# Macaron block of FFN, Mamba mixer and FFN on one core: mixer units of 256, 512, 512, 512, 256 tokens, ten FFN slots, reordered first loads and a seven-bank first slot

## The chip, the cores and the metric

One core of one Trainium2 chip. The time is device microseconds of one execution. The kernel before took 645.14 us, the median of three runs (640.37 to 645.53).

## What is computed

The input is 2 sequences of 1024 tokens with 128 features, so 2048 tokens. Everything is in f32.

```python
def ffn(x):                         # 8 experts, the best 2 per token, hidden size 512
    w = softmax(x @ Wg + bg); top_w, top_idx = top_k(w, 2)
    cw = top_w / (top_w.sum() + 1e-8)            # spread to [tokens, 8]
    out = sum(cw[:, e:e+1] * (gelu(x @ W1[e] + b1[e]) @ W2[e] + b2[e]) for e in range(8))
    return layernorm(out) * gamma + beta

def mamba(x):                       # inner size 256, 16 states, 4 taps
    x, z = split(x @ in_proj_w); x = silu(causal_conv4(x) + conv_b)
    dt_low, B, C = split(x @ x_proj_w); dt = softplus(dt_low @ dt_proj_w + dt_bias)
    h[t] = exp(dt[t] * A) * h[t-1] + dt[t] * B[t] * x[t];  y[t] = h[t] . C[t]
    return ((y + D_param * x) * silu(z)) @ out_proj_w

x = x + 0.5 * ffn(layernorm(x)); x = x + mamba(layernorm(x)); x = x + 0.5 * ffn(layernorm(x))
```

All eight experts are computed for all tokens, and the routing weights, mostly zero, are multiplied in.

## The kernel before

**Units and slots.** The tokens are cut into five mixer units (`UNITS`, line 38: sequence, first tile, number of 128 token tiles): 256, 256, 512, 512 and 512 tokens. FFN work is cut into nine slots (`SLOTS`, line 40; the first number tells which of the two FFNs): slots 0 to 4 are the first FFN of units 0 to 4, slot 5 is the second FFN of units 0 and 1 together, slots 6 to 8 that of units 2 to 4. Slots 0 and 1 have 256 tokens, the others 512.

**An FFN slot.** A slot has 16 ticks of 4 steps. Four ticks are a round of two experts: eight W1 results (`w1`, line 1157: three matmuls of a split f32r product, lines 1141 to 1143), a GELU of each on ACT (`gelu`, line 943), eight W2 products (`w2_`, line 1169; each f32 matmul shows as two in the profile), a gate on DVE that adds b2 and multiplies by the routing weights (`gate`, line 742), and an add on POOL (`add_expert`, line 595). Results pass through three PSUM banks (`work`, `WB = 3`); `bank_free` (line 1145) makes PE wait until the GELU or gate of the use three before has read the bank:

```python
prior = use - WB
...
if i < RE * M:
    pe.wait_ge(gelu_done, NB1 * k + RE * M * j + i + 1)
else:
    pe.wait_ge(gate_done, E * k + RE * j + i - RE * M + 1)
```

Ahead of a slot stand the norm of its tokens (`pre_norm`, `pre_rstd`, `pre_apply`), the turn of x on PE (`turn_x`), the split into high and low parts (`x_high` on ACT, `pre_split` on DVE), the router (`logits`, `route_top`, `softmax_exp`, `route_rest`), and the routing weights' way through DRAM: `cw_copy` on ACT, then on SP `store_gates` and four `spread` loads that broadcast two experts each (`SPREAD_AT` says at which ticks). After a slot stand the turn of the sum (`turn_out`), its norm (`out_norm`), `out_apply`, and the affine with the residual (`out_affine`).

**The mixer.** A unit's front (`FRONT`: norm, input projections with the taps, SiLU, x_proj, dt) runs beside a slot. Its recurrence is 16 pairs, one per state (`pair` on DVE: two products, two scans and one product, lines 801 to 822; `pair1` and `pair2` on POOL; `decays` on ACT; `load_bc` on SP). Its output projection (`out_proj`, `m_add`) ends it. The state goes from a unit to the next one of the same sequence in `carry`.

**What sets the order.** Each engine runs its own program in order, and all five are written out from the same tables: `PAIR_TICKS` (at which ticks of a slot pairs stand), `PRE_AT`, `OUT_AT`, `FRONT_AT`, `AFTER_AT` (the slot, and the step of each part), `GATE_AT`, and `GAP`, the slots whose preparation can't be laid beside the slot before, so that it stands between them (0, 7 and 8). A table says where an instruction stands in its engine's queue; when it runs, semaphores decide.

**The start.** SP issues the first x, seven small loads (b1, three mixer vectors, b2, bg, Wg, lines 416 to 422), then the weights in the order W1 of experts 0 to 3, W2 of 0 and 1, W1 of 4 to 7, W2 of 2 and 3; after the first `spread` comes `load_rest` (line 439) with thirteen more. DVE waits for all seven small loads and splits Wg before the first norm (lines 847 to 849). PE first turns the small vectors into columns (line 1285). In slot 0, step 31 (`SETUP_AT`), DVE and ACT set up the mixer's weights, and the norms of units 1 to 4 stand at tick 6 (`FIRST_NORMS`).

**The end.** Slot 8 is unit 4's second FFN. Its preparation waits for unit 4's mixer. In the tail the sum of the eight experts is complete after POOL's last add; it is turned, normed, applied, and half of the affine runs on POOL, half on DVE (`last_affine`).

## Time and profile before

| what | us |
|---|---|
| median of three runs | 645.14 |
| the profiled run's own time | 644.12 |
| span of its profile | 642.3 |
| first W1 matmul of slot 0 | 14.42 |
| first W1 matmul of slots 1, 2, 7, 8 | 54.16, 107.50, 506.08, 576.07 |
| granted TensorE clock, mean | 0.924 |

Durations and idle times come from the one profiled execution. In a row of the timeline the bracket names the idle time ahead of the instruction and what ended it. A matmul's duration overlaps the next one's, so the pace of PE is read from starts. A clock of 1.00 is 2.4 GHz, 0.5 is 1.2 GHz.

### The profile page before, as it was taken

Reading aid. Unit: us, or ns where it says so; the run is one execution under the profiler, and the core shown is the slowest. Engines: PE = TensorE matmul, PEld = TensorE weight load, DVE = VectorE, ACT = ScalarE, POOL = GpSimd, SP = SyncE. Lnnn points to the kernel's source line nnn. Section 1 sums busy time; section 2 is a strip of 40 time slices with the busy share of each in tenths; the row PEclk is TensorE's granted clock in tenths of the full one; section 3 lists DMA queues with packets and bytes.
Section 4 is the critical chain, followed back from the end, with each engine's and each line's share of the span. In section 5 each row is a group of like instructions: output and inputs, shape, how many; then the busy total and the mean of one; then the engine's idle time right before and its main releaser. Section 6 shows DMA issues by size and latency. Waiting matters only on the chain.

```text
span 642.3 us, 7343 instructions
## 1 busy us (share of the span) xinstructions
PE 527.1 (82%) x1903; PEld 337.9 (53%) x1903; DVE 451.0 (70%) x927; ACT 460.8 (72%) x723; POOL 409.0 (64%) x488
## 2 busy tenths in 40 slices
PE   2879868998997888895987897868987799949992
PEld 2768557555654444554544554525544555546650
DVE  3563048496986849897698999999997698942003
ACT  1547598989995898696799799858784597525630
POOL 1074016685697826989774999696999379920234
PEclk9989878999997998896998998977999599979997
DMA  7531022533351332533422434253344075002010
GB/s 215 143 114 48 11 83 45 149 71 89 69 150 49 58 115 66 164 116 88 124 70 65 151 83 131 67 163 97 106 126 120 1 196 148 1 1 82 19 45 21
DMA packets 39878, 58.75 MB, mean 91 GB/s; under 512 B 3398, under 2 KB 22532, under 8 KB 39836
## 3 DMA queue, kind: packets, MB, share of 16 engines
q1 hardware_dynamic: 39276, 58.14, 32.5%
q8 instruction: 15, 0.25, 0.2%
q14 instruction: 27, 0.22, 0.1%
q10 hardware_dynamic: 560, 0.15, 0.1%
HBM read 56.84 MB, written 1.44 MB: 91 GB/s over the span
## 4 chain that ended last, share of the span: by engine, by line
PE 30%; DVE 21%; POOL 18%; ACT 15%; issue 12%; SPq 2%; DMA 1%; DVEq 0%; POOLq 0%; ACTq 0%
PE work L1177 13%; DVE state L812 4%; DVE drive L817 4%; POOL seen_p L559 4%; POOL y_acc L576 4%; PE work L1141 4%; PE work L1142 3%; PE work L1143 3%; ACT decay L1066 3%; POOL y_acc L572 3%; ACT hid L951 2%; POOL acc L603 1%; DVE dtu L787 1%; ACT L1066 1%; POOL on L613 1%
## 5 line engine op out<-in xcount | busy, mean ns | idle before, releaser
L1177 PE MATMUL work<-hid,w 128*128 128x512 f32 (+1 forms) x576 | 237.8, 560 | 6.7 <-ACT hid L951 6.7
L951 ACT ACTIVATE hid<-work,cols 128x512 f32<-128x512 f32 (+1 forms) x288 | 176.4, 641 | 59.5 <-PE work L1143 57.4
L1177 PEld LDWEIGHTS work<-hid,w 128*128 128x128 f32 x576 | 111.4, 198 | 101.5 <-issue 81.6
L1141 PE MATMUL work<-x_hi,w_hi 128*128 128x512 f32 (+1 forms) x288 | 131.2, 456 | 31.7 <-DVE gated L747 19.7
L603 POOL TENSOR_TENSOR acc<-acc,gated 128x512 f32<-128x512 f32 (+1 forms) x54 | 65.6, 1214 | 78.5 <-DVE gated L747 76.9
L1142 PE MATMUL work<-x_lo,w_hi 128*128 128x512 f32 (+1 forms) x288 | 113.7, 395 | 0.0
L1143 PE MATMUL work<-x_hi,w_lo 128*128 128x512 f32 (+1 forms) x288 | 113.5, 394 | 0.0
L747 DVE SCALAR_TENSOR_TENSOR gated<-work,cols,cwB 128x512 f32<-128x512 f32 (+1 forms) x72 | 48.7, 686 | 81.9 <-PE work L1177 63.0
L559 POOL TENSOR_TENSOR seen_p<-state,bc 128x512 f32<-128x512 f32 (+1 forms) x79 | 83.5, 1057 | 19.8 <-DVE state L812 17.8
L1141 PEld LDWEIGHTS work<-x_hi,w_hi 128*128 128x128 f32 x288 | 59.3, 206 | 61.9 <-DVE gated L747 24.4
L572 POOL TENSOR_TENSOR y_acc<-y_acc,seen 128x512 f32<-128x512 f32 (+1 forms) x75 | 80.9, 1078 | 12.0 <-DVE seen L822 11.2
L1066 ACT ACTIVATE decay<-dt,a_neg 128x512 f32<-128x512 f32 (+1 forms) x160 | 87.5, 623 | 0.3
L576 POOL TENSOR_TENSOR y_acc<-y_acc,seen_p 128x512 f32<-128x512 f32 (+1 forms) x74 | 80.7, 1091 | 0.0
L1142 PEld LDWEIGHTS work<-x_lo,w_hi 128*128 128x128 f32 x288 | 59.9, 208 | 12.7 <-issue 5.0
L1143 PEld LDWEIGHTS work<-x_hi,w_lo 128*128 128x128 f32 x288 | 59.7, 207 | 11.3
L812 DVE TENSOR_TENSOR_SCAN state<-decay,carry,drive 128x512 f32<-128x512 f32 (+1 forms) x48 | 52.4, 1092 | 1.8 <-issue 1.8
L817 DVE TENSOR_TENSOR_SCAN drive<-decay,carry,drive 128x512 f32<-128x512 f32 (+1 forms) x48 | 52.0, 1084 | 0.0
L822 DVE TENSOR_TENSOR seen<-drive,bc 128x512 f32<-128x512 f32 (+1 forms) x80 | 46.2, 578 | 3.3
L951 ACT ACT_TABLE_LOAD x36 | 46.2, 1283 | 0.9 <-issue 0.2
L801 DVE TENSOR_TENSOR drive<-dtu,bc 128x512 f32<-128x512 f32 (+1 forms) x80 | 46.5, 582 | 0.3
L804 DVE TENSOR_TENSOR drive<-dtu,bc 128x512 f32<-128x512 f32 (+1 forms) x80 | 46.5, 582 | 0.0
L600 POOL TENSOR_TENSOR acc<-gated 128x512 f32<-128x512 f32 (+1 forms) x9 | 10.4, 1160 | 42.9 <-DVE gated L747 42.9
(147 smaller groups left out, 668.8 us busy)
## 6 DMA issues: line engine op xcount, KB each, us to landing
bc<-bc_scratch SPq DMA_DIRECT2D x48, 512.0 KB, 4.9
cwB<-gate_scratch SPq DMA_DIRECT2D x28, 512.0 KB, 4.1
bc<-bc_scratch SPq DMA_DIRECT2D x32, 256.0 KB, 4.6
decay<-in_L_ffn_W SPq DMA_DIRECT2D x8, 256.0 KB, 4.4
w<-in_L_ffn_W SPq DMA_DIRECT2D x8, 256.0 KB, 5.6
cwB<-gate_scratch SPq DMA_DIRECT2D x8, 256.0 KB, 4.9
xs<-in_L_attn_hidden_states SPq DMA_DIRECT2D x3, 256.0 KB, 5.2
bc<-in_L_attn_conv_w SPq DMA_DIRECT2D x1, 512.0 KB, 4.7
```

The source lines that it names most:

```text
L559: g.tensor_tensor(seen_p[:, 0:w], state[:, q % 2, 0:w], bc[:, q % BCR, 1, 0:w], ALU.mult).then_inc(seen_p_made, 1)
L572: g.tensor_tensor(y_acc[:, 0, 0:w], first[:, 0, 0:w], seen[:, q % 2, 0:w], ALU.add).then_inc(added0, 1)
L576: g.tensor_tensor(y_acc[:, 1, 0:w], first[:, 1, 0:w], seen_p[:, 0:w], ALU.add).then_inc(added1, 1)
L603: g.tensor_tensor(acc[:, 0:w], acc[:, 0:w], gated[:, e % 2, 0:w], ALU.add).then_inc(acc_added, 1)
L812: v.tensor_tensor_scan(state[:, q % 2, 0:w], d1, a1, first[1], ALU.mult, ALU.add).then_inc(scanned1, 1)
L817: v.tensor_tensor_scan(a0, d0, a0, first[0], ALU.mult, ALU.add).then_inc(scanned0, 1)
L951: s.activation(hid[:, e % RE * M + m, 0:w], work[use % WB][:, 0:w], ACT.Gelu, bias=b1_col[:, e * M + m:e * M + m + 1]).then_inc(gelu_done, 1)
L1066: s.activation(decay[:, i % DEC, 0:w], dt[:, u % 2, h, 0:w], ACT.Exp, scale=a_neg[:, h, n:n + 1]).then_inc(decay_made, 1)
L1141: t_.matmul(dst, hi_w, hi_x, start=True, stop=False)
L1142: t_.matmul(dst, hi_w, lo_x, start=False, stop=False)
L1143: return t_.matmul(dst, lo_w, hi_x, start=False, stop=True)
L1177: last = t_.matmul(work[use % WB][:, 0:w], w2[:, e, m, :], hid[:, e % RE * M + m, 0:w], start=m == 0, stop=m == M - 1)
```

## The change

**Units and slots.** The units become 256, 512, 512, 512 and 256 tokens: the second unit takes four tiles, and the last two tiles of sequence 0 become the last unit. The second FFN of unit 0 is a slot of its own, so there are ten slots of 256, 512, 512, 512, 256, 256, 512, 512, 512 and 256 tokens; gaps stand before slots 8 and 9. All tables are new; a line of them tells:

```diff
-UNITS = ((0, 0, 2), (0, 2, 2), (1, 0, 4), (0, 4, 4), (1, 4, 4))
-SLOTS = ((1, (0,)), (1, (1,)), (1, (2,)), (1, (3,)), (1, (4,)), (2, (0, 1)), (2, (2,)), (2, (3,)), (2, (4,)))
+UNITS = ((0, 0, 2), (0, 2, 4), (1, 0, 4), (1, 4, 4), (0, 6, 2))
+SLOTS = ((1, (0,)), (1, (1,)), (1, (2,)), (1, (3,)), (1, (4,)), (2, (0,)), (2, (1,)), (2, (2,)), (2, (3,)), (2, (4,)))
...
-GAP = {0: 0, 7: 1, 8: 0}
+GAP = {0: 0, 8: 0, 9: 0}
-FIRST_NORMS = 6
+FIRST_NORMS = {1: 7, 2: 7, 3: 12, 4: 13}
-SPREAD_AT = (2, 4, 10)
+SPREAD_AT = (2, 3, 13)
-SETUP_AT = 31
+SETUP_AT = 57
```

The pairs of slots 1 to 7 were 4, 13, 17, 12, 15, 9, 9 with one in gap 7; those of slots 1 to 8 are 4, 15, 12, 10, 6, 8, 10, 15. Unit 4's front stands in slot 6 (before: slot 5) and ends at step 1 of slot 7.

**Seven banks for the first slot.** While slot 0 runs, the four banks that the mixer will use later (`dtu`, `drive`) serve as work banks too.

```diff
+    def ring(use):
+        return use % (WB + 2 * H) if use < USES else use % WB
+    @lru_cache(None)
+    def last_in_ring(use):
+        return max((i for i in range(max(0, use - WB - 2 * H), use) if ring(i) == ring(use)), default=None)
...
+        work += dtu + drive
...
-                prior = use - WB
-                if prior < 0:
+                prior = last_in_ring(use)
+                if prior is None:
+                    if ring(use) == WB + 2 * H - 1:
+                        pe.wait_ge(cols_made, 1)
                     return
```

**First loads.** ACT issues the five vectors first; Wg and bg get a semaphore of their own; the weights come in another order, and after x_hi ACT issues eight loads. A one-element exp loads ACT's table at the start.

```diff
+            load_w1(0)
+            sp.dma_start(wg_in, Wg).then_inc(ld_wg, 16)
+            sp.dma_start(bg_sb[:, :], bg.rearrange("(a e) -> a e", a=1).to_broadcast([P, E])).then_inc(ld_wg, 16)
+            load_w1(1)
+            load_w2(0)
+            load_w2(1)
+            load_w1(2)
+            load_w1(3)
+            load_w2(4)
+            load_w2(5)
...
                     if k == 0:
+                        spread(k, 1)
                         load_rest()
...
+            s.activation(warm[:, :], sp_bias[:, 0:1], ACT.Exp)
...
             pre_apply(0)
             x_high(0)
+            for e in (2, 3):
+                act.dma_start(w2[:, e], W2[e].rearrange("(m p) d -> p m d", p=P)).then_inc(ld_w2[e], 16)
+            for e in (4, 5, 6, 7):
+                act.dma_start(w1_in[e], W1[e]).then_inc(ld_w1[e], 16)
+            for u in (1, 2):
+                act.dma_start(x_unit(u), unit_rows(hidden, u)).then_inc(ld_x[u], 16)
             softmax_exp(0)
+            act.wait_ge(cols_made, 1)
```

DVE's first instructions on data, before (`f_st` and `f_mv` are the norm of unit 0, `w_hi` and `w_lo` the split of an expert's W1, `wg_hi` and `wg_lo` that of Wg, `cols` the turned vectors, `x_lo` the low part of x):

```order
L660 CAST wg_hi<-seen 128x8
L662 TENSOR_TENSOR wg_lo<-seen,wg_hi 128x8
L666 BN_STATS f_st<-xs 128x6 x2
L670 BN_AGGR f_mv<-f_st 128x2 x2
L851 COPY cols<-bank 128x46
L660 CAST w_hi<-decay 128x512
L662 TENSOR_TENSOR w_lo<-decay,w_hi 128x512
L686 TENSOR_TENSOR x_lo<-bank,x_hi 128x256
L660 CAST w_hi<-decay 128x512
L662 TENSOR_TENSOR w_lo<-decay,w_hi 128x512
```

and after:

```order
L687 BN_STATS f_st<-xs 128x6 x2
L691 BN_AGGR f_mv<-f_st 128x2 x2
L681 CAST w_hi<-decay 128x512
L683 TENSOR_TENSOR w_lo<-decay,w_hi 128x512
L707 TENSOR_TENSOR x_lo<-bank,x_hi 128x256
L681 CAST wg_hi<-seen 128x8
L683 TENSOR_TENSOR wg_lo<-seen,wg_hi 128x8
L875 COPY cols<-drive 128x46
L681 CAST w_hi<-decay 128x512
L683 TENSOR_TENSOR w_lo<-decay,w_hi 128x512
L717 TENSOR_TENSOR lg<-bank,bg_sb 128x16
```

The norm moved ahead of Wg's split, and that split and the copy of the columns moved behind `x_lo`.

SP's queue from the first store of routing weights on, before (`gate_scratch` is their place in DRAM, `cwB` the broadcast):

```order
L451 DMA gate_scratch<-cwT 8x256
L459 DMA cwB<-gate_scratch 128x2x256
L429 DMA w2<-in_L0_ffn_W2 128x4x128 x4
L432 DMA xs<-in_L0_attn_hidden_states 128x2x128
L432 DMA xs<-in_L0_attn_hidden_states 128x4x128 x3
L443 DMA state<-in_L0_attn_in_proj_w 128x512
L444 DMA bc<-in_L0_attn_conv_w 128x1024
L445 DMA xp_sb<-in_L0_attn_x_proj_w 128x2x96
L446 DMA dtw_sb<-in_L0_attn_dt_proj_w 64x256
L447 DMA wout_sb<-in_L0_attn_out_proj_w 128x2x128
L459 DMA cwB<-gate_scratch 128x2x256 x3
```

and after:

```order
L471 DMA gate_scratch<-cwT 8x256
L479 DMA cwB<-gate_scratch 128x2x256 x2
L441 DMA w2<-in_L0_ffn_W2 128x4x128 x2
L458 DMA state<-in_L0_attn_in_proj_w 128x512
L459 DMA bc<-in_L0_attn_conv_w 128x1024
L460 DMA xp_sb<-in_L0_attn_x_proj_w 128x2x96
L461 DMA dtw_sb<-in_L0_attn_dt_proj_w 64x256
L462 DMA wout_sb<-in_L0_attn_out_proj_w 128x2x128
L463 DMA gamma_h<-in_L0_ffn_gamma 128x128
L464 DMA beta_h<-in_L0_ffn_beta 128x128
L465 DMA a_neg<-in_L0_attn_A_log 128x2x16
L467 DMA xs<-in_L0_attn_hidden_states 128x4x128
```

The second spread (of experts 2 and 3) moved ahead of all remaining loads, four of W2 became two, gamma, beta and A_log came from ACT's queue, and units 1 and 2 of x went to it.

**The last add.** In the last slot POOL no longer adds the last expert; PE turns the sum without it and adds the turned last gate in PSUM.

```diff
+                if k == K - 1:
+                    pe.wait_ge(acc_added, ADDS * k + ADDS - 1)
+                    for j in range(tiles(k)):
+                        t_.matmul(turned(k, j), acc[:, j * P:(j + 1) * P], ident[:, :], start=True, stop=False)
+                    pe.wait_ge(gate_done, E * k + E)
+                    for j in range(tiles(k)):
+                        last = t_.matmul(turned(k, j), gated[:, (E - 1) % 2, j * P:(j + 1) * P], ident[:, :],
+                                         start=False, stop=True)
```

PE's last instructions, before:

```order
L1141 MATMUL work<-x_hi,w_hi 128x512
L1142 MATMUL work<-x_lo,w_hi 128x512
L1143 MATMUL work<-x_hi,w_lo 128x512
L1177 MATMUL work<-hid,w 128x512 x8
L1217 MATMUL bank<-ident,acc 128x128 x4
```

and after:

```order
L1172 MATMUL work<-x_hi,w_hi 128x256
L1173 MATMUL work<-x_lo,w_hi 128x256
L1174 MATMUL work<-x_hi,w_lo 128x256
L1210 MATMUL work<-hid,w 128x256 x8
L1251 MATMUL dtu<-ident,acc 128x128 x2
L1254 MATMUL dtu<-ident,gated 128x128 x2
```

The W2 products have 256 columns instead of 512, and two tiles are turned in two steps where four were turned in one.

## Rows read from the trace of the kernel before

**Rows 1.** The page's first part: busy us, share of the span, instructions of each engine.

```profile
PE 527.1 (82%) x1903; PEld 337.9 (53%) x1903; DVE 451.0 (70%) x927; ACT 460.8 (72%) x723; POOL 409.0 (64%) x488
```

**Rows 2.** Windows: stretch, length; busy us of PE, PEld, DVE, ACT, POOL; clock; DMA.

```profile
14.40:54.20 39.80, 32.99 (x174) 29.48 (x174) 25.10 (x91) 22.63 (x45) 12.54 (x22) 0.96 0.40 106
54.20:107.50 53.30, 42.02 (x224) 35.13 (x223) 20.99 (x60) 39.87 (x80) 15.43 (x29) 0.87 0.19 51
107.50:173.60 66.10, 61.38 (x232) 37.58 (x231) 49.17 (x129) 60.81 (x103) 46.23 (x77) 1.00 0.36 89
345.20:427.80 82.60, 70.41 (x245) 42.03 (x243) 79.16 (x126) 66.53 (x99) 70.38 (x66) 0.96 0.42 117
427.80:506.10 78.30, 62.07 (x198) 37.76 (x197) 67.28 (x90) 55.17 (x76) 67.70 (x58) 0.85 0.37 104
107.50:560.90 453.40, 390.99 (x1298) 234.27 (x1296) 381.17 (x705) 365.48 (x546) 353.70 (x396) 0.93 0.37 101
560.90:576.10 15.20, 5.78 (x33) 5.19 (x33) 5.99 (x14) 3.53 (x6) 5.76 (x7) 0.76 0.00 1
576.10:629.00 52.90, 52.42 (x169) 31.64 (x169) 9.72 (x33) 25.25 (x39) 12.80 (x13) 0.97 0.13 46
629.00:642.30 13.30, 0.66 (x4) 0.42 (x4) 4.10 (x12) 1.51 (x4) 5.91 (x9) 0.67 0.07 20
```

**Rows 3.** PE's timeline: the first W1 matmul of slot 1's first two rounds.

```profile
54.16 0.47 PE L1141 MATMUL work<-x_hi,w_hi 128*128 128x256 f32 x1
...
61.00 0.47 PE L1141 MATMUL work<-x_hi,w_hi 128*128 128x256 f32 x1
```

**Rows 4.** The chain in order of time: start, us, work; two rounds of slot 8.

```profile
597.18 6.87 PE work L1177 x16
...
609.65 6.87 PE work L1177 x16
```

**Rows 5.** Timeline of slot 0: start us, us, engine, line, operation; idle before, releaser.

```profile
0.72 0.44 SPq L415 DMA_DIRECT2D xs<-in_L_attn_hidden_states  x1
...
3.39 0.44 SPq L422 DMA_DIRECT2D seen<-in_L_ffn_Wg  x1
...
5.80 0.17 DVE L660 CAST wg_hi<-seen 128x8 fp32r<-128x8 f32 x1 [4.78 <-DMA seen<-in_L_ffn_Wg]
...
9.27 1.28 ACT L956 ACT_TABLE_LOAD   x1 [9.27 <-POOL f_nm L546]
10.57 0.88 ACT L956 ACTIVATE xn<-xs,f_nm,f_rs 128x128 f32<-128x128 f32 x2
...
14.42 0.56 PE L1141 MATMUL work<-x_hi,w_hi 128*128 128x256 f32 x1
...
17.25 1.21 ACT L951 ACTIVATE hid<-work,cols 128x256 f32<-128x256 f32 x3
...
17.78 0.58 PE L1141 MATMUL work<-x_hi,w_hi 128*128 128x256 f32 x1 [1.08 <-ACT hid L951]
...
27.42 0.39 PE L1141 MATMUL work<-x_hi,w_hi 128*128 128x256 f32 x1 [1.40 <-DVE gated L747]
...
32.26 7.08 SPq L459 DMA_DIRECT2D cwB<-gate_scratch  x3
...
37.30 0.23 ACT L1113 ACTIVATE a_neg<-a_neg 128x32 f32<-128x32 f32 x1 [5.01 <-DMA wout_sb<-in_L_attn_out_proj_w]
```

**Rows 6.** Groups by form, ACT and DVE: count, busy us, mean ns, idle before.

```profile
L951 ACT ACTIVATE hid<-work,cols 128x512 f32<-128x512 f32 x224 | 149.0, 689 | 46.8 <-PE work L1143 45.0
L951 ACT ACTIVATE hid<-work,cols 128x256 f32<-128x256 f32 x64 | 27.4, 472 | 12.7 <-PE work L1143 12.5
L822 DVE TENSOR_TENSOR seen<-drive,bc 128x256 f32<-128x256 f32 x32 | 13.2, 413 | 0.0
L812 DVE TENSOR_TENSOR_SCAN state<-decay,carry,drive 128x256 f32<-128x256 f32 x16 | 11.8, 735 | 0.0
```

**Rows 7.** Timeline of the tail: POOL's last add of an expert.

```profile
629.85 1.26 POOL L603 TENSOR_TENSOR acc<-acc,gated 128x512 f32<-128x512 f32 x1 [0.42 <-DVE gated L747]
```

More of the change, by code:

```diff
@@ L102, in wait @@
+AFTER = ("proj", "m_add")
+AFTER_AT = {0: (2, (55, 60)),
+            1: (4, (26, 26)),
+            2: (6, (26, 30)),
+            3: (7, (63, 63))}
+GATE_AT = {0: (18, 18),
+           1: (11, 12),
+           2: (13, 14),
+           3: (14, 17),
+           4: (11, 16),
+           5: (16, 16),
+           6: (15, 16),
+           7: (12, 20),
+           8: (16, 20),
+           9: (19, 33)}
 def wait(eng, sem, value):
@@ L283, in macaron @@
         sp_bias = sb("sp_bias", [P, 3])
+        warm = sb("warm", [P, 1])
         sp_r = sb("sp_r", [P, H, UT])
@@ L642, in _ @@
                         adds(k, step)
-                        if k == 0 and step == M * FIRST_NORMS:
-                            for i in range(1, K):
-                                if not second(i):
-                                    pre_rstd(i)
+                        for i, tick in FIRST_NORMS.items():
+                            if (k, step) == (0, M * tick):
+                                pre_rstd(i)
                         for u, _ in front_steps(k, step, ("rstd",)):
@@ L751, in out_norm @@
                 dve.wait_ge(out_turned, k + 1)
-                ln_stats(lambda j: bank[:, j * D:(j + 1) * D], 0, tiles(k), o_st, o_mv, o_stat, o_moment, k)
+                ln_stats(lambda j: turned(k, j), 0, tiles(k), o_st, o_mv, o_stat, o_moment, k)
             def front(u, step):
@@ L911, in _ @@
                         gates(k, step)
-                        if k == 0 and step == M * FIRST_NORMS:
-                            for i in range(1, K):
-                                if not second(i):
-                                    pre_norm(i)
+                        for i, tick in FIRST_NORMS.items():
+                            if (k, step) == (0, M * tick):
+                                pre_norm(i)
                         if k == 0 and step == SETUP_AT:
@@ L950, in gelu @@
                     wait(act, work_full, prior + 1)
-                s.activation(hid[:, e % RE * M + m, 0:w], work[use % WB][:, 0:w], ACT.Gelu,
+                s.activation(hid[:, e % RE * M + m, 0:w], work[ring(use)][:, 0:w], ACT.Gelu,
                              bias=b1_col[:, e * M + m:e * M + m + 1]).then_inc(gelu_done, 1)
@@ L987, in out_apply @@
                     act.wait_ge(ffn_added, k)
-                ln_apply(lambda j: bank[:, j * D:(j + 1) * D], tiles(k), on, o_rs, o_nm, applied_o)
+                ln_apply(lambda j: turned(k, j), tiles(k), on, o_rs, o_nm, applied_o)
             def x_half(u, h):
@@ L1165, in w1 @@
                 cut = slice(m * P, (m + 1) * P)
-                three(work[use % WB][:, 0:w], w1_hi[:, e, cut], w1_lo[:, e, cut],
+                three(work[ring(use)][:, 0:w], w1_hi[:, e, cut], w1_lo[:, e, cut],
                       x_hi[:, k % 2, 0:w], x_lo[:, k % 2, 0:w]).then_inc(work_full, 1)
@@ L1176, in w2_ @@
                 pe.wait_ge(gelu_done, NB1 * k + e * M + m + 1)
-                last = t_.matmul(work[use % WB][:, 0:w], w2[:, e, m, :], hid[:, e % RE * M + m, 0:w],
+                last = t_.matmul(work[ring(use)][:, 0:w], w2[:, e, m, :], hid[:, e % RE * M + m, 0:w],
                                  start=m == 0, stop=m == M - 1)
@@ L1180, in w2_ @@
                     last.then_inc(work_full, 1)
-            read = [cols_made, 1]
+            read = [ident_made, 1]
             def bank_use(reader, value):
```

120 lines of the change are left out of this document (52 added, 68 removed), and 32 rows, old and new, of tables (FRONT_AT, PAIR_TICKS, PRE_AT).

## Prediction

> **What bounds the kernel now.** I read the page's busy shares first, then the trace cut at the first W1 matmul of each FFN slot, then the timeline at both ends. Over the span no engine is full: PE 82%, ACT 72%, DVE 70%, POOL 64% [rows 1]. But the stretches differ, and each has to be read by itself [rows 2]:
>
> - 0 to 14.4 us: loads and the first norm, hardly any matmuls.
> - Slot 0 (256 tokens) takes 39.8 us and slot 1 (256) 53.3. One round (two experts, a quarter of a slot) of 256 tokens took 6.84 us where nothing was in its way, 54.16 to 61.00 [rows 3], so four are 27.4: the two slots spend 12 and 26 us on waits and on what stands beside the experts.
> - Slots 2 to 7 take 453.4 us, with PE busy 391.0, DVE 381.2, ACT 365.5, POOL 353.7. Four engines at 78 to 86%, coupled by queues that run in order: a balanced stretch with no single bound.
> - From 560.9 the mixer is over, and nothing covers the last chain: 15.2 us in which PE mostly waits for the last unit's projection, norm and logits, 52.9 us of slot 8 with DVE busy 9.7, and 13.3 us of tail. Together 81.4 us.
>
> So the ends cost what their chains contain, and the middle what four engines let through. A round of 512 took 12.47 us, 597.18 to 609.65 [rows 4]: cutting a slot in two costs PE little, 2 x 6.84 against 12.47.
>
> **The change part by part.**
>
> *Start.* Before, DVE's first work on loaded data is the split of Wg at 5.80 us, behind loads of which Wg's was issued at 3.39; only then comes the norm of unit 0, ACT's table load at 9.27, and the first W1 matmul at 14.42 [rows 5]. After, the norm waits for its own load alone. It was issued at 0.72; with the 2.4 us that Wg's load took from issue to use it lands at 3.1, and the norm starts 2.7 us earlier. The table load, 1.28 us, is done ahead of the norm's result by the warm-up. Against that, the Wg split and the copy of the columns now stand between the x_lo split and the logits: three instructions of 0.17, 0.5 us. 14.4 - 2.7 - 1.3 + 0.5 = 10.9, so **-3.5** (bounds -2 and -5).
>
> Eight loads move into ACT's queue ahead of the first exp, and what is queued behind them is that exp, a table load and the first GELU. An issue took 0.44 us on SP [rows 5]: ACT is held for 3.5 us, and the first GELU starts near 14 instead of 17.25. With seven banks PE makes seven results before it needs one back, so nothing stops behind it. The Trainium skill, DMA: Bandwidth & Descriptors, "Issuing engines are not separate DMA queues", says that loads started by two engines run on the same DMA engines and that only the starting engine's time is saved. I book no bandwidth anywhere, so by that rule the sum stays.
>
> *Slot 0.* Three waits go: PE stood 1.1 us for a bank at 17.78, 1.4 us at 27.42 for a gate that waited for its routing weights, and ACT 5.0 us at 37.30 for the mixer's loads, with PE behind it [rows 5]. Seven banks take the first away; the second spread of routing weights, issued at 32.26 behind the whole list of remaining loads, now stands directly behind the first spread; the set-up moves from step 31 to 57, when its loads have long landed. It adds 1.3 us, as slot 0 now prepares 512 tokens instead of 256 for the next slot. 39.8 - 7.5 + 1.3 = 33.6: **-6.2** (bounds -1, if other waits take their place, and -12.4, four clean rounds). Slot 1 starts at 44.5 instead of 54.2.
>
> *Slot 1* becomes 512 tokens with the front of unit 0 (256) and four pairs of 256. The nearest stretch is slot 2 of before: 512 tokens, a front of 256, thirteen such pairs, 66.1 us with PE busy 61.4 [rows 2]. With nine pairs fewer I take PE's 61; bounds 58 and 66. Against 53.3: **+7.7**.
>
> *Slots 2 to 8* carry what slots 2 to 7 carried: 3072 tokens, 76 pairs, fronts of 512, 512, 512 and 256. New is what two narrow slots cost over one wide one: 64 GELUs of 472 ns for 32 of 689, 8.2 us [rows 6], and, by the order of both programs, eleven more table loads of 1283 ns, 14.1 us. So ACT would be busy 365.5 + 22.3 = 388, still under PE's 391. If all of it is hidden it costs 0, if none, +22. ACT was idle a fifth of the stretch; I take a quarter, **+6**. The tables are redrawn at the same time and could fit better by 12 or worse by 25: PE's share of this stretch, 86%, would be 89 or 82; slot 6 alone had 79 [rows 2].
>
> The Trainium skill, ScalarE: Activation LUTs, "What ACT_TABLE_LOAD costs", adds a drain of about 1380 ns to each 1283. The trace does not show it: the load at 9.27 ended at 10.55, and the next ACTIVATE began at 10.57 [rows 5]. By the page the eleven would cost ACT 29 us, and by the same quarter the sum would be 4 us more.
>
> *The end.* The gap of 15.2 us works on four tiles, and now on two: 7.6 if all of it halves, 15.2 if nothing does; I take 11, near the middle. Slot 9 is four rounds of 6.84, and 2 for its first matmuls at the lower clock, as slot 8 took 52.9 against four rounds of 12.47: 29.4. In the tail POOL's last add, 1.26 us at 629.85 [rows 7], becomes two matmuls for each of two tiles, and norm, apply and affine work on half the tiles: between 6.7 and 13.3, and as the final store with its landing doesn't halve, 9. 49.4 against 81.4: **-32** (bounds -25 and -38).
>
> Sum: -3.5 - 6.2 + 7.7 + 6 - 32 = -28; 642.3 - 28 = 614.3, and with the 1.8 us that the profiled run of 644.12 has around its span, 616. That run stands 1.0 us under the median of 645.14; I leave it there.
>
> **The rivals.**
>
> 1. *The middle gets better*: -12 instead of +6, 598. For it: DVE has no more to do than before, and slot 5 of before, 82.6 us with DVE busy 79 [rows 2], is relieved, as its fifteen pairs of 512 are spread over other slots. Against it: ACT's 22 us.
> 2. *ACT becomes the bound of the middle.* At its share of before (365.5 of 453.4, 81%) 388 us need 481, +28 instead of +6: 638. For it: slot 2 of the new order has fifteen table loads and 32 GELUs, 41 us [rows 6], beside some thirty decays and the whole front of unit 1. Against it: ACT's idle time was waiting for PE's results, not lack of room.
> 3. *Unit 4's pairs run behind slot 8 instead of beside it* (slower). Fifteen of its sixteen pairs are placed in slot 8, their decays in ACT's queue between that slot's GELUs. A 256 pair takes DVE 2.7 us, three products of 0.41 and two scans of 0.73 [rows 6]: fifteen are 40 us. If they stand uncovered in the last gap: 656. It decides from a first pair of unit 4 later than slot 8's last round. Against it: the front of unit 4 ends one step into slot 7, and its first pair is placed at the last tick of slot 7, nearly a slot of slack.
> 4. *No change.* Slots 4 and 5 both fall to latency chains, as slot 1 of before did, 53.3 us with PE busy 42.0 [rows 2]. Each runs a whole front or a whole second FFN in 256 tokens of matmuls; slot 4 has ten pairs of 512 to hide in as well. 25 us more in the middle and only 1 saved in slot 0: 616 + 25 + 5 = 646.
>
> **How the numbers follow.** A measurement of this kernel tells about 1% from no change: 638.7 to 651.6. Chances: forecast (605 to 627) 0.50, rival 1 (590 to 605) 0.18, rival 2 (627 to 639) 0.18, rival 4 (639 to 651) 0.08, rival 3 0.06. Faster is the first three with a little of rival 4's near edge, 0.88; the same 0.06; slower, rival 3, 0.06. All likely cases have one sign, so the range runs from rival 1's time to short of rival 2's: 597 to 635.
>
> **What would show it.** Right: first W1 matmul near 11, slot 1 near 44, slots 2 to 8 at 445 to 470 us with ACT busy near 388, the last W2 matmul of slot 8 at 560 to 570, and then under 50 us. Wrong: ACT held for longer than 5 us by its load issues; PE waiting for banks in slot 0; DVE still scanning after slot 8's last W2 matmul; a last stretch of 55 us or more.

## The result and the profile after

The changed kernel takes 645.88 us (median of 20 runs, 643.62 to 647.32); the kernel before, run on the same chip, 640.65 us (20 runs, 638.50 to 645.59). The ratio is 1.006, with a 95% interval of 1.0039 to 1.008: half a per cent slower, inside the 1% that the prediction calls no change, where 616 us were forecast. The profiled run of before stands 3.5 us above that median, so the spans differ by less, 643.1 against 642.3; the terms below are made against the spans, as the sum was.

| part | before | after | forecast | measured |
|---|---|---|---|---|
| start, to the first W1 | 14.42 | 10.54 | -3.5 | -3.9 |
| slot 0 | 39.74 | 31.15 | -6.2 | -8.6 |
| slot 1 | 53.34 | 65.78 | +7.7 | +12.4 |
| slots 2 to 8 for slots 2 to 7 | 453.4 | 485.9 | +6 | **+32.5** |
| last gap, slot and tail | 81.4 | 49.7 | -32 | -31.7 |
| span | 642.3 | 643.1 | -28 | +0.8 |

The start came out a little better than forecast, the end as forecast, and the middle took all of it back. The page's first part, after, answers to [rows 1]:

```profile
PE 531.0 (83%) x2069; PEld 360.9 (56%) x2069; DVE 452.6 (70%) x954; ACT 479.3 (75%) x769; POOL 413.7 (64%) x505
```

ACT gained 18.5 us of work, POOL 4.7, PE 3.9, DVE 1.6. So the 32 us are not the added work of any one engine. The windows of the changed kernel, one for each slot from slot 0 on, with the gaps ahead of slots 8 and 9 and the tail (columns as in [rows 2]: stretch, length; busy us of PE, PEld, DVE, ACT, POOL; clock; DMA share, GB/s):

```profile
10.54:41.69 31.15, 30.32 (x184) 27.73 (x184) 21.86 (x86) 21.82 (x48) 10.02 (x20) 1.00 0.58 172
41.69:107.47 65.78, 60.70 (x220) 38.00 (x219) 24.68 (x51) 48.42 (x81) 24.09 (x33) 0.95 0.20 60
107.47:194.22 86.75, 71.39 (x237) 42.08 (x235) 63.95 (x149) 72.75 (x109) 57.30 (x83) 0.94 0.29 90
194.22:284.45 90.23, 71.56 (x223) 41.87 (x221) 73.33 (x136) 67.01 (x95) 62.07 (x67) 0.92 0.32 88
284.45:359.23 74.78, 53.03 (x233) 42.17 (x231) 58.94 (x102) 61.96 (x97) 59.16 (x66) 0.79 0.33 93
359.23:399.27 40.04, 33.07 (x187) 29.39 (x185) 38.42 (x85) 34.05 (x62) 29.57 (x39) 0.91 0.32 93
399.27:464.44 65.17, 61.16 (x236) 38.12 (x235) 48.63 (x84) 55.39 (x84) 50.98 (x52) 1.00 0.33 100
464.44:525.43 60.99, 54.16 (x172) 31.82 (x171) 53.59 (x76) 49.03 (x72) 51.97 (x44) 0.97 0.41 117
525.43:539.77 14.34, 5.50 (x33) 4.91 (x32) 5.59 (x16) 3.15 (x7) 6.17 (x9) 0.72 0.00 1
539.77:593.36 53.59, 53.59 (x169) 32.34 (x169) 46.45 (x110) 43.06 (x69) 42.55 (x56) 0.95 0.44 104
593.36:602.78 9.42, 3.15 (x18) 2.56 (x17) 3.25 (x9) 2.54 (x4) 4.04 (x7) 0.67 0.00 0
602.78:634.30 31.52, 29.97 (x169) 27.36 (x170) 7.66 (x33) 16.55 (x39) 9.89 (x13) 0.88 0.13 42
634.30:643.10 8.80, 1.16 (x9) 0.78 (x7) 2.44 (x8) 0.81 (x2) 2.85 (x7) 0.68 0.06 17
```

And three windows of the kernel before that stand beside those of [rows 2]: its slots 3, 4 and 7.

```profile
173.60:257.10 83.50, 71.95 (x238) 42.47 (x236) 62.75 (x151) 68.81 (x106) 56.56 (x86) 0.94 0.32 90
257.10:345.20 88.10, 71.72 (x229) 42.69 (x228) 73.84 (x133) 71.70 (x103) 69.35 (x76) 0.90 0.36 102
506.10:560.90 54.80, 53.46 (x169) 31.74 (x169) 48.98 (x79) 42.46 (x61) 43.47 (x37) 0.96 0.37 102
```

To find the place, set each slot of after beside the slot of before with the same FFN tokens and the same width of mixer front beside them:

| FFN tokens, front | before | after | difference |
|---|---|---|---|
| 512, front of 512 | slot 3: 83.5 | slot 2: 86.8 | +3.2 |
| 512, front of 512 | slot 4: 88.1 | slot 3: 90.2 | +2.1 |
| 512, front of 512; after: 256 with it, 256 without | slot 5: 82.6 | slots 4 and 5: 74.8 + 40.0 | **+32.2** |
| 512, front of 256 | slot 2: 66.1 | slot 6: 65.2 | -0.9 |
| 512, no front, with the gap behind | slot 6: 78.3 | slot 7: 61.0 + 14.3 | -3.0 |
| 512, no front | slot 7: 54.8 | slot 8: 53.6 | -1.2 |

Five of the six rows agree within 3.2 us, about as much as the profiled run of before stands above its median, though the slots hold from 8 to 17 pairs of the recurrence each. The whole loss is in one place: where a wide slot became two narrow ones. That row is not like for like in its other work: DVE is busy 97.4 us in slots 4 and 5 together and ACT 96.0, where the wide slot had 79.2 and 66.5 [rows 2]. Experiments 4 and 5 take this up.

### The profile page after: what moved, and what is told of

Read it like the earlier page. It is cut to its first block, busy times and chain, and to the rows that moved or that the text cites. A ratio compares the mean times of both kernels' runs of the same rounds, so it can differ in the third digit from the quotient of the medians.

```text
span 643.1 us, 7811 instructions
## 1 busy us (share of the span) xinstructions
PE 531.0 (83%) x2069; PEld 360.9 (56%) x2069; DVE 452.6 (70%) x954; ACT 479.3 (75%) x769; POOL 413.7 (64%) x505
## 4 chain that ended last, share of the span: by engine, by line
PE 40%; ACT 25%; DVE 15%; issue 9%; POOL 8%; DMA 1%; ACTq 1%; DVEq 0%; POOLq 0%
PE work L1210 15%; PE work L1172 6%; ACT hid L975 6%; PE work L1173 5%; PE work L1174 5%; ACT decay L1090 5%; DVE state L833 3%; DVE drive L838 3%; ACT L1090 3%; ACT L975 3%; POOL y_acc L597 2%; ACT xn L980 2%; POOL y_acc L593 1%; POOL acc L624 1%; DVE gated L768 1%
## 5 line engine op out<-in xcount | busy, mean ns | idle before, releaser
L1210 PE MATMUL work<-hid,w 128*128 128x512 f32 (+1 forms) x608 | 231.3, 527 | 7.1 <-ACT hid L975 7.1
L1210 PEld LDWEIGHTS work<-hid,w 128*128 128x128 f32 x608 | 115.7, 196 | 90.4 <-issue 69.1
L1172 PE MATMUL work<-x_hi,w_hi 128*128 128x512 f32 (+1 forms) x302 | 135.1, 447 | 32.7 <-DVE gated L768 16.7
L624 POOL TENSOR_TENSOR acc<-acc,gated 128x512 f32<-128x512 f32 (+1 forms) x59 | 64.2, 1088 | 77.2 <-DVE gated L768 74.9
L1172 PEld LDWEIGHTS work<-x_hi,w_hi 128*128 128x128 f32 x302 | 64.0, 212 | 59.6 <-DVE gated L768 22.3
L1173 PEld LDWEIGHTS work<-x_lo,w_hi 128*128 128x128 f32 x302 | 64.3, 213 | 12.3 <-issue 5.5
L1174 PEld LDWEIGHTS work<-x_hi,w_lo 128*128 128x128 f32 x302 | 63.6, 211 | 9.6
```

The source lines that it names most:

```text
L624: g.tensor_tensor(acc[:, 0:w], acc[:, 0:w], gated[:, e % 2, 0:w], ALU.add).then_inc(acc_added, 1)
L1172: t_.matmul(dst, hi_w, hi_x, start=True, stop=False)
L1173: t_.matmul(dst, hi_w, lo_x, start=False, stop=False)
L1174: return t_.matmul(dst, lo_w, hi_x, start=False, stop=True)
L1210: last = t_.matmul(work[ring(use)][:, 0:w], w2[:, e, m, :], hid[:, e % RE * M + m, 0:w], start=m == 0, stop=m == M - 1)
```

## Experiments

Ratios are to the kernel before, run in the same rounds; the changed kernel's is 1.006. The median of the kernel before lay between 640.7 and 643.1 us in these rounds, so a difference of two medians from different rounds is good to some 2 us. My first theory was A, the loss sits in the tables of the middle, with C (table loads) as its rival for the cause; then P, the front's chain stands in too few steps, against N, narrow slots carry the same chains as wide ones. N in its sharper form, and what is left of P, are tried from experiment 4 on.

**1. Start and tail apart from the tables.** The first run is the changed kernel with `UNITS`, `SLOTS` and the tables of before, the second is the kernel before with those of the changed one (`SETUP_AT` and `FIRST_NORMS` stay with the start):

```diff
# e1: in the changed kernel
-UNITS = ((0, 0, 2), (0, 2, 4), (1, 0, 4), (1, 4, 4), (0, 6, 2))
+UNITS = ((0, 0, 2), (0, 2, 2), (1, 0, 4), (0, 4, 4), (1, 4, 4))
...
# e2: in the kernel before
-UNITS = ((0, 0, 2), (0, 2, 2), (1, 0, 4), (0, 4, 4), (1, 4, 4))
+UNITS = ((0, 0, 2), (0, 2, 4), (1, 0, 4), (1, 4, 4), (0, 6, 2))
...
```

> The changed kernel with the units, slots and all tables of the kernel before; what stays of the change is the order of the first loads, the warm-up, the seven banks of slot 0, the set-up at step 57, and POOL's last add as matmuls. Theory A (the loss sits in the redrawn units and tables alone, and start, middle and end add up): the start gives its 12.5 us as in the changed kernel, the tail 2, so 626 to 630 us. Theory B (what starts earlier is lost again, since the middle waits for something else than the FFN): 636 to 642, with slots 2 to 7 longer than their 453 us. Theory C (the wait for ACT's table loads grows with the number of loads): as A, since the loads of the middle stay at their number.

> The kernel before with the units, slots and tables of the changed kernel alone; start, banks, set-up and last add as before. Theory A: the 12.5 us of the start are missing and 2 of the tail, so 657 to 662 us. Theory B: 645 to 650, the same as the changed kernel, since an early start is lost in its middle.

Old tables with the new start and tail: 633.01 us, ratio 0.985 (0.981 to 0.989). New tables with the old start and tail: 662.95 us, 1.031 (1.027 to 1.035). Windows of the first run, then of the second: start, slot 0, the slots up to the last gap, the rest.

```profile
0.00:10.24 10.24, 2.26 (x10) 1.77 (x10) 3.82 (x14) 2.75 (x5) 2.73 (x15) 1.00 0.75 206
10.24:45.58 35.34, 28.91 (x174) 26.10 (x174) 24.48 (x91) 18.50 (x43) 13.74 (x22) 0.98 0.53 155
45.58:548.35 502.77, 430.23 (x1520) 269.04 (x1518) 402.15 (x764) 404.77 (x625) 368.34 (x424) 0.93 0.35 96
548.35:630.30 81.95, 61.56 (x216) 39.50 (x216) 19.84 (x59) 30.21 (x49) 23.18 (x27) 0.88 0.10 33
```

```profile
0.00:14.81 14.81, 2.29 (x9) 1.76 (x10) 3.99 (x15) 2.54 (x4) 2.86 (x15) 1.00 0.75 229
14.81:58.29 43.48, 34.82 (x183) 31.48 (x184) 25.24 (x91) 24.22 (x48) 13.47 (x22) 0.88 0.34 97
58.29:611.91 553.62, 467.00 (x1690) 301.98 (x1688) 410.64 (x800) 433.04 (x671) 379.50 (x442) 0.91 0.31 90
611.91:662.30 50.39, 33.64 (x185) 29.92 (x184) 13.34 (x50) 19.87 (x45) 17.47 (x28) 0.80 0.09 29
```

In the middle the parts add up. The new tables' middle is 553.6 us with the old start and 551.7 with the new one (41.69 to 593.36); the old tables' middle is 502.8 with the new start and 506.7 with the old one. Theory A stands for the place of the loss, B falls. In slot 0 the parts don't add up: the new start takes 12.3 us from it with the new tables (43.5 to 31.2) and 4.4 with the old ones (39.7 to 35.3). So by the spans the new start and tail are worth 19 us beside the new tables and 12 beside the old, and both runs missed what A expected, the first by 3 us, the second by 1. The first run's tail of four tiles gains 0.3 where 2 were expected. It is the fastest kernel of this study, 1.5% under before.

**2. ACT's table loads.** In either kernel the decays use the GELU's function:

```diff
-s.activation(decay[:, i % DEC, 0:w], dt[:, u % 2, h, 0:w], ACT.Exp,
+s.activation(decay[:, i % DEC, 0:w], dt[:, u % 2, h, 0:w], ACT.Gelu,
```

> The changed kernel in which the decays use the GELU's function instead of the exponential: the computation is changed in these 160 instructions, their number and shape stay. About 28 table loads ahead of decays and some 28 of the 41 ahead of GELUs fall away, 72 us of ACT. Theory C (the middle lost its 26 us beyond the forecast to table loads between GELUs and decays): 26 us or more faster, under 620, and clearly more than the same edit gives in the kernel before. Theory A (the chains of front and norm, waiting in order, made the loss): both kernels gain alike, 5 to 20 us, and slots 2 to 4 still last 20 us longer than the busiest engine's sum.

> The same edit in the kernel before: 25 loads ahead of decays and about as many ahead of GELUs go, 64 us of ACT. Theory C: it gains much less than the changed kernel, under 10 us. Theory A: it gains the same as the changed kernel within 5 us.

642.11 us, ratio 0.9998 (0.997 to 1.002), and 639.44, 0.996 (0.993 to 0.999): 4 us under the changed kernel, 2.5 under the kernel before. The loads ahead of GELUs and decays, in the changed kernel and then in this run (count; busy us, mean ns):

```profile
L975 ACT ACT_TABLE_LOAD x41 | 52.6, 1283 | 0.9 <-PE work L1210 0.2
L1090 ACT ACT_TABLE_LOAD x28 | 35.9, 1283 | 1.6 <-DVE dt L801 1.1
```

```profile
L975 ACT ACT_TABLE_LOAD x21 | 26.9, 1283 | 0.4
L1090 ACT ACT_TABLE_LOAD x5 | 6.4, 1283 | 1.1 <-DVE dt L801 1.1
...
191.42:282.17 90.75, 72.65 (x222) 42.90 (x221) 74.02 (x136) 60.28 (x90) 62.71 (x67) 0.89 0.31 88
282.17:355.42 73.25, 50.45 (x233) 40.56 (x231) 58.79 (x102) 55.12 (x91) 59.07 (x66) 0.81 0.33 95
```

ACT lost 51 us of work (479.3 to 428.4), and slots 3 and 4, in the two windows, last 90.8 and 73.3 us as against 90.2 and 74.8. ACT's share isn't what sets the middle; theory C falls, and with it the forecast's way of pricing narrow slots by ACT's extra work. Both kernels gain alike, as A said, but less than the 5 us that A expected at least.

**3. The chain from affine to front.** In slot 3 of the changed kernel DVE waits 5.5 us for the affine with pairs queued behind, then PE 4.5 for the front's turn. First I moved steps: fronts of slots 2 and 3 six steps later (and two of slot 2's pairs one tick), or norm and affine of slots 2 and 3 (in slots 3 and 4) earlier. Then I cut the dependence in both kernels: the front reads a loaded tile `xr`, and the add behind the mixer waits for the affine in its place. These two kernels compute something else:

```diff
# e5
-            1: (2, (8, 7, 12, 17, 17, 18, ...
-            2: (3, (18, 18, 21, 23, 23, 24, ...
+            1: (2, (14, 13, 18, 23, 23, 24, ...
+            2: (3, (24, 24, 27, 29, 29, 30, ...
# e6
-          2: (3, 10, 11, 9, 17),
-          3: (5, 5, 16, 23, 26),
+          2: (6, 7, 5, 11, 9),
+          3: (5, 7, 9, 16, 14),
# e7, e8
-dve.wait_ge(ffn_added, first_ffn(u) + 1)
-ln_stats(lambda j: xs[:, UNIT_AT[u] + j, :], 0, UNIT_TILES[u], m_st, ...
+dve.wait_ge(ld_xr, 16)
+ln_stats(lambda j: xr[:, j, :], 0, UNIT_TILES[u], m_st, ...
```

> The changed kernel with the fronts of units 1 and 2 (slots 2 and 3) six steps later, and unit 1's first pairs at ticks 12 and 13 instead of 10, 11 and 12 where they would stand ahead of its front's end. Theory P (placement: the chain from the affine through the norm of the front to its turn stands in too few steps, so DVE waits 5.5 us with pairs queued behind, ACT 3.4 and PE 4.5 one after the other): PE's waits for xm in slots 2 and 3, 11.0 us, fall under 4, and the kernel becomes 4 to 10 us faster, 636 to 642. Theory N (ten slots, two of them narrow in the middle, each carry the same chain, wherever it stands): within 2 us of the changed kernel's 645.9, the wait moves to another place of the same slot.

> The changed kernel with the norm, apply and affine of slots 2 and 3 (standing in slots 3 and 4) at the steps that they had in the kernel before: affine at step 9 instead of 17 and 14 instead of 26, the fronts untouched. Theory P: the front finds its input earlier, 3 to 8 us faster, 638 to 643. Theory N: within 2 us of 645.9.

> The changed kernel in which every mixer front reads a loaded tile of the input instead of the sum that the affine makes, so no front waits for the FFN ahead of it; the mixer's input is thereby another one, instructions and shapes stay, and one load of 256 KB is added. Theory P: the whole chain from affine to front costs the changed kernel 12 to 25 us, 621 to 634, all of it in slots 2 to 4. Theory N: under 6 us.

> The same edit in the kernel before. Theory P: its tables gave that chain more room, so it gains 8 us or less (PE's waits for xm in its slots 2 to 4 are 9.3 us). Theory N: it gains the same as the changed kernel within 3 us.

672.21 us, 1.045 (1.039 to 1.051); 650.62, 1.012 (1.008 to 1.016); 644.19, 1.003 (1.000 to 1.005); 639.51, 0.995 (0.992 to 0.998). Theory P falls as far as these runs try it: moving steps costs 26 and 5 us, and cutting the dependence gives 2 us in the changed kernel and 3 in the kernel before. (The 11.0 us of waits that theory P named are 4.5 in slot 3 and 6.5 in slot 4. With the fronts later, slot 3's fell to 2.4, but PE then waited 9.4 us for `x_lo` and 5.6 for `xm_s`, and slots 2 and 3 took 201.3 us instead of 177.0.) Slot 3's timeline shows why the cut gives so little. The changed kernel, then the run with the cut:

```profile
219.85 0.87 DVE L687 BATCH_NORM_STATS2 m_st<-xs 128x6 f32<-128x128 f32 x4 [5.51 <-POOL xs L638]
...
224.90 1.11 PE L1295 MATMUL bank<-ident,xm 128*128 128x128 f32 x4 [4.46 <-ACT xm L980]
```

```profile
213.69 0.86 DVE L690 BATCH_NORM_STATS2 m_st<-xr 128x6 f32<-128x128 f32 x4
...
217.94 1.30 POOL L641 TENSOR_TENSOR xs<-xs,on 128x512 f32<-128x512 f32 x1
219.20 1.27 POOL L624 TENSOR_TENSOR acc<-gated 128x512 f32<-128x512 f32 x1
220.56 0.23 POOL L565 TENSOR_SCALAR m_rs<-m_mv 128x4 f32<-128x4 f32 x1
...
224.23 1.12 PE L1299 MATMUL bank<-ident,xm 128*128 128x128 f32 x4 [4.35 <-ACT xm L984]
```

DVE's statistics come 6.2 us earlier (the slot itself starts 0.5 earlier), but POOL's first step on them stands in its queue behind the affine and an add of the FFN, and starts at 220.56, as against 221.22 without the cut. PE's wait stays at 4.4 us. The wait that the trace names was the last of several of nearly equal length; taking away one uncovered the next. The run therefore tells nothing of a chain with its POOL steps moved as well, which I didn't try.

**4. What fills slots 4 and 5.** Here I had set the slots beside their like (the second table). Four runs change the width of one kind of work there, not the number of its instructions; what they leave out makes three of them compute something else:

```diff
# e9, e10: in w1, w2_, gelu, gate, add_expert
-w = tokens(k)
+w = 64 if k in (4, 5) else tokens(k)       # e10: 512
# e11: in pair, pair1, pair2, decays
-w = width(u)
+w = 64 if u == 2 else width(u)
# e12: in the front's functions
+w = 64 if u == 3 else width(u)
```

> The changed kernel in which the FFN of slots 4 and 5 works on 64 of its 256 columns (W1, GELU, W2, gate and add; the rest of those columns isn't computed). Theory N (slots 4 and 5 together take 114.9 us where the wide slot 5 of the kernel before took 82.6, all other slots agree with their like within 3.2 us; the two narrow slots have too little FFN to cover unit 3's front, unit 2's pairs and the preparations): they last as long without their FFN, so 0 to 10 us faster, 636 to 646. Rival F (the narrow FFN itself is the cost: 64 short GELUs, 16 gates, their waits for one another): slots 4 and 5 fall by 25 us or more, to 620 or less.

> The changed kernel in which the FFN of slots 4 and 5 works on 512 columns instead of 256, that is on 512 tokens more than there are (W1, GELU, W2, gate and add). Eight rounds of 12.47 instead of 6.84 are 45 us more of PE. Theory N: most of that hides beside what fills these slots anyway, 5 to 25 us slower, 651 to 671. Rival F: all of it shows, 40 us or more, over 685.

> The changed kernel in which the sixteen pairs of unit 2 (nine in slot 4, six in slot 5, one in slot 6), with their decays and POOL's part, work on 64 of 512 columns. Theory N, with the pairs as what fills the two slots: some 16 x 4 us of DVE work go, slots 4 and 5 fall from 115 to about 85, 616 to 626. If the front and its chain fill slot 4 instead: under 12 us faster, and only in slot 5.

> The changed kernel in which unit 3's front (beside slot 4) works on 64 of 512 columns from its split to dt; its norm and its turn stay whole. Theory N with the front's chain as what fills slot 4: slot 4 falls from 75 to 55 or less, 620 to 632. With the pairs as what fills it: under 8 us faster.

644.38 us, 1.002 (1.000 to 1.005); 667.70, 1.038 (1.034 to 1.042); 634.36, 0.985 (0.981 to 0.989); 641.51, 0.998 (0.995 to 1.000). Slots 4 and 5 in the four runs, in this order:

```profile
283.99:355.92 71.93, 52.56 (x233) 44.44 (x231) 57.03 (x106) 56.25 (x97) 56.60 (x66) 0.63 0.35 97
355.92:396.30 40.38, 39.59 (x186) 38.52 (x186) 36.71 (x85) 30.89 (x63) 28.01 (x40) 0.50 0.29 97
```

```profile
284.17:367.92 83.75, 70.68 (x233) 42.97 (x231) 61.80 (x106) 69.42 (x97) 61.13 (x66) 0.92 0.28 83
367.92:421.13 53.21, 52.90 (x187) 32.34 (x185) 40.38 (x85) 44.20 (x64) 36.68 (x42) 1.00 0.30 87
```

```profile
284.77:356.48 71.71, 51.33 (x232) 40.55 (x231) 29.61 (x102) 54.56 (x97) 32.51 (x66) 0.83 0.33 97
356.48:389.65 33.17, 30.21 (x186) 26.90 (x185) 17.43 (x88) 29.59 (x63) 16.23 (x42) 1.00 0.38 114
```

```profile
283.25:354.50 71.25, 51.32 (x232) 44.35 (x231) 57.15 (x104) 55.20 (x97) 58.05 (x66) 0.71 0.35 98
354.50:394.06 39.56, 33.09 (x186) 29.59 (x185) 38.01 (x84) 34.09 (x62) 29.38 (x39) 0.91 0.34 98
```

Slot 4 took 74.8 us. With the FFN's instructions on a quarter of their columns it takes 71.9, with an eighth of the pairs' width 71.7, with an eighth of the front's 71.3, and with twice the FFN only 83.8: nine us for 256 more tokens. No single kind of work sets its length. The profile follows the chain of work that ended last back from the last instruction; this is its part in slot 4, in us by engine ("issue" is time in which the engine waited for nothing that the profile shows):

| kernel | slot 4 | ACT | DVE | POOL | PE | issue |
|---|---|---|---|---|---|---|
| changed | 74.8 | 27.0 | 15.6 | 11.8 | 8.8 | 11.2 |
| FFN at 64 columns | 71.9 | 17.7 | 7.3 | 15.7 | 21.8 | 9.1 |
| pairs at 64 | 71.7 | 22.7 | 6.1 | 9.1 | 27.1 | 6.4 |
| front at 64 | 71.2 | 0 | 34.7 | 9.8 | 13.7 | 12.3 |
| FFN at 512 | 83.8 | 19.7 | 9.7 | 8.0 | 39.9 | 6.1 |

When one kind of work is made smaller, the chain runs through other engines and is nearly as long. That points to several chains of about 71 us side by side; a run that narrows two kinds at once would tell, and there is none.

Each half of my own expectation for the last two runs falls, that either the pairs or the front fill slot 4. Rival F falls by its numbers, but these runs keep all 64 GELUs and 16 gates with their waits. That their number isn't the cost is seen where nothing stands beside them: slot 9 of the changed kernel holds the same narrow FFN in 31.5 us, slot 8 of before the wide one in 52.9 [rows 2]. Two narrow ones would be 10 us more than one wide, not 32.

Slot 5 is another matter: DVE was busy 38.4 of its 40.0 us. With narrow pairs it shrinks to 33.2, in which PE is busy 30.2, and with 512 columns it grows by 13.2. That it didn't shrink with the narrow FFN shows less than it seems, since PE itself is busy 39.6 of 40.4 us there, at a clock of 0.50. As the last section shows, the narrower FFN took nothing off PE. In slot 4 too the clock fell in that run, from 0.79 to 0.63, and PE's part of the chain grew.

The clock is also a rival for the loss itself: 0.79 and 0.91 in slots 4 and 5, 0.96 in the wide slot. No run isolates it. PE has 8.8 and 4.9 us of the chain in the two slots; if all of that had run at half clock, full clock would save 7 of the 32 us. That is an estimate from the chain.

**5. Half of a wide slot.** The same question put to the kernel before:

```diff
# e13: in w1, w2_, gelu, gate, add_expert of the kernel before
-w = tokens(k)
+w = 256 if k == 5 else tokens(k)
```

> The kernel before in which the FFN of its slot 5 (units 0 and 1 together, second FFN) works on 256 of its 512 columns; the other half isn't computed. Theory N (a slot with a mixer front of 512 beside it lasts about as long with half the FFN, so the wide slot carried its second half nearly for nothing, and the changed kernel pays for that half with a slot of its own of 40 us): slot 5 goes from 82.6 to 75 us or more, the kernel is 0 to 9 us faster, 634 to 643. Rival (the forecast's reckoning, that FFN width is paid at PE's pace): 22 us less PE work, 15 us or more faster, under 628.

637.83 us, 0.994 (0.992 to 0.996). Its slot 5, which took 82.6:

```profile
342.92:422.65 79.73, 52.07 (x245) 41.56 (x243) 73.93 (x126) 59.35 (x100) 66.45 (x66) 0.85 0.41 118
```

Half of the FFN gone, 18 us of PE's work less, and the slot is 2.9 us shorter. In the kernel before, 256 tokens of the second FFN ride along beside a front of 512 and fifteen pairs for 3 us. In the changed kernel 256 tokens of them have a slot to themselves, which lasts 40. Theory N is shown for this slot. The clock doesn't explain it away: it fell from 0.96 to 0.85, but PE's part of the chain in the slot fell as well, from 16.1 to 8.3 us, and DVE has the largest part in both, 38.0 and 32.7.

**6. Whether the order within a slot can be mended.** All steps of `turn_out`, `out_proj`, the front and the preparation share one PSUM bank, `bank`, and in slot 4 of the changed kernel it stands unused from 304.5 (the add of unit 1's projection) to 312.4 (the front's turn). So the next slot's preparation was moved into such holes:

```diff
# e14 (and, for e15, also slots 3 and 4 of PRE_AT)
-          5: (4, (29, 28, 44, 49, 48, 50, 52, 58, 60, 61, 65, 64, 59)),
+          5: (4, (14, 16, 20, 27, 27, 28, 29, 30, 34, 38, 65, 64, 59)),
# e16, in the kernel of e1
-          5: (4, (23, 31, 35, 38, 37, 39, 44, 42, 46, 53, 59, 58, 63)),
+          5: (4, (10, 12, 16, 20, 20, 21, 22, 23, 46, 53, 59, 58, 63)),
```

> The changed kernel with slot 5's preparation moved, within slot 4, from behind unit 3's front to ahead of it: norm, turn, split, logits and the top two at steps 14 to 30 instead of 28 to 58, where the shared bank stood unused for 8 us between unit 1's projection and the front's turn. Theory Q (slot 4 is one chain of some dozen uses of the single shared bank, out, projection, front, preparation, each waiting for its reader): the preparation's 12 us of chain leave the end of the slot, 4 to 12 us faster, 634 to 642. Rival R (ACT, DVE and POOL at 80% each are simply full with small steps in order, and whichever step is moved pushes another): within 2 us of 646, or slower.

> As the run with the preparation moved in slot 4, and the same in slots 2 and 3, where the bank stood unused for 10 and 11 us ahead of the front's turn. Theory Q: 8 to 25 us faster, 621 to 638. Rival R: within 3 us of 646, or slower.

> The kernel with the tables of before and the new start and tail (633.0 us) with slot 5's preparation moved ahead of unit 3's front in slot 4 (norm to top two at steps 10 to 23 instead of 23 to 46), where the bank stood unused for 20 us. Theory Q: 4 to 12 us faster, 621 to 629. Rival R: 631 or more.

649.02 us, 1.011 (1.010 to 1.013); 654.15, 1.022 (1.018 to 1.025); 642.95, 1.002 (0.999 to 1.005), 10 us above the kernel that it was made from. PE's waits in slot 4 of the first of them (us in total, times, longest):

```profile
PE work L1172 <- DVE gated L768: 8.7, 2, 8.1
...
PE bank L1234 <- DVE x_lo L707: 3.5, 1, 3.5
```

In the hole the preparation waits 3.5 us for its own split. The wait of 8.1 us comes later, at 357.7, near the end of the slot: the gate that the next W1 waits for stands in DVE's queue behind two whole pairs (348.6 to 357.2). In the changed kernel the like wait, at 347.3, was 3.7 us long, behind one pair. The slot grew from 74.8 to 80.0 us. Theory Q falls for these moves, and the times are those of R, whose reason (that the engines are simply full) was not tried. All five kernels with moved steps (two in experiment 3, three here), the moves chosen from waits and holes in the trace, are slower than what they were made from.

**7. Two of the start's terms.** Each is put back alone, in the changed kernel:

```diff
# e17
-return use % (WB + 2 * H) if use < USES else use % WB
+return use % WB
# e18
-SETUP_AT = 57
+SETUP_AT = 31
```

> The changed kernel with three work banks in slot 0 instead of seven; the mixer's four banks stay empty there. By the forecast's part for slot 0 the extra banks save the one wait for a bank in the first round, 1.1 us, and let PE run ahead of a first GELU that starts late: 1 to 4 us slower if that shows at the end, and within 1 us of the changed kernel if slot 1 waits for its preparation anyway.

> The changed kernel with the mixer's set-up at step 31 of slot 0 as in the kernel before, instead of step 57. The mixer's loads are now issued earlier than before, but behind the other weights. By the forecast's part for slot 0 ACT and DVE wait for these loads at step 31 with the GELUs behind them, 5 us: 3 to 6 us slower; if the loads have landed by then, within 1 us.

652.57 us, 1.016 (1.013 to 1.019), and 651.33, 1.013 (1.010 to 1.017): 7 and 5 us slower than the changed kernel by the medians, 7.4 and 7.1 by the spans. With three banks, slot 0 and slot 1; with the early set-up, the same and ACT's wait in slot 0:

```profile
10.25:44.63 34.38, 31.45 (x184) 28.40 (x184) 22.22 (x86) 22.72 (x48) 10.37 (x20) 1.00 0.55 161
44.63:113.92 69.29, 61.77 (x221) 38.57 (x219) 24.36 (x51) 48.29 (x81) 23.61 (x33) 0.95 0.21 58
```

```profile
10.54:48.77 38.23, 32.67 (x183) 30.19 (x184) 25.47 (x91) 23.20 (x48) 9.97 (x20) 0.91 0.48 141
48.77:114.59 65.82, 60.75 (x221) 38.10 (x219) 21.03 (x45) 47.43 (x80) 21.16 (x32) 0.95 0.22 60
...
30.11 0.23 ACT L1144 ACTIVATE a_neg<-a_neg 128x32 f32<-128x32 f32 x1 [4.88 <-DMA a_neg<-in_L_attn_A_log]
```

The banks save 3.2 us in slot 0 and 3.5 in slot 1, more than the 1 to 4 expected; the set-up's wait is the 5 us that the forecast took from [rows 5], and slot 0 loses 7.1, all of which reaches the end of the profiled run. From slot 2 on neither run changes: slots 2 to 8 take 486.8 and 485.9 us, as against 485.9.

## Why the prediction was wrong

*Start* (-3.5, measured -3.9): right, and by its steps. The norm starts at 3.13 us instead of 6.09, 3.0 earlier where 2.7 were reckoned, and the first GELU at 13.66, where "near 14" was said. ACT's eight load issues lasted from 8.07 to 12.08, 4.0 us for the 3.5 reckoned, and held the exp back by 0.8: its input was ready at 11.30, and it began at 12.13. Slot 0 doesn't show it, as PE, with seven banks, was busy 30.3 of its 31.2 us.

*Slot 0* (-6.2, measured -8.6): right in kind, within its bounds. The banks were worth 3.2 us in this slot, not 1.1, as the run with three banks shows, and the set-up's 5 us are as reckoned.

*Slot 1* (+7.7, measured +12.4): at the far end of its bounds, 65.8 of 58 to 66. The step that failed is "With nine pairs fewer I take PE's 61". Three slots of 512 tokens with a front of 256 took 66.1, 65.8 and 65.2 us with 13, 4 and 8 pairs: the number of pairs, though not all of one width, didn't matter over this range.

*Slots 2 to 8* (+6, measured +32.5, outside the bounds of -12 and +25): the step that failed is "New is what two narrow slots cost over one wide one: 64 GELUs of 472 ns for 32 of 689, 8.2 us [...] eleven more table loads". The sum over the engines was right (ACT forecast busy 388, measured 386.4; ten more table loads), the price was not, because it was a price in work. The right one was the length of a slot that is not filled by its FFN: the wide slot 5 carried half of its tokens for 3 us, and with two narrow slots in its place the stretch was 32 us longer. Already [rows 2] showed it: slot 1 of before, 256 tokens beside a front of 256, took 53.3 us where 512 tokens beside the same front took 66.1, so 256 more tokens cost 13, not the 22 of four rounds of 12.47 over 6.84. The sentence that "cutting a slot in two costs PE little" took a pace that is only seen where nothing stands beside the experts.

*The end* (-32, measured -31.7): right in kind, and its parts within 2.1 us: gap 9.4 (11), slot 9 31.5 (29.4), tail 8.8 (9). That the sum is right to 0.3 is luck, as the gap's error offsets the slot's. Slot 9 took 4.2 us over four clean rounds where 2 were reckoned (slot 8's excess, 52.9 over four rounds of 12.47, is 3.0): its granted clock was 0.50 until 610.2, and PE waited 1.6 us for the routing weights.

*The rivals.* Number 4 named the place and, nearly, the size: slots 4 and 5, 25 us, 646 us, with a chance of 0.08. It was held too unlikely because slot 4 "has ten pairs of 512 to hide in as well". That was no reason: work that hides in a slot does not make the slot shorter. That its total is the measured one is partly luck: its 5 us lost in slot 0 did not come, and slot 1 lost 4.7 more than forecast instead. Its mechanism is shown for slot 4 only as far as that no single kind of work sets the length. In slot 5 DVE was busy 96% of the time, so it is no pure latency chain, though 21 us less of DVE's work shortened it by only 6.9. Rival 2, ACT as the bound, would have given a similar loss, 28 us, but falls with the table loads: 51 us less of ACT's work gave 4 us.

On those loads the Trainium skill (ScalarE: Activation LUTs, "What ACT_TABLE_LOAD costs") adds a drain of about 1380 ns to each. The trace disagrees here too, and more clearly than at 9.27, where ACT had done nothing before: the exp ended at 12.35, the load ahead of the first GELU, at 12.37, lasted 1.28 us, and the GELU began at 13.66, which leaves no room for a drain on either side.

What stays open is which sequence of steps makes 72 us of slot 4, whatever is made smaller. That several chains through four queues lie side by side is argued from the chain table, not shown; that the steps could be reordered to advantage is not excluded by three tries by hand.
